# First-table matmuls of a product-key expert layer in two 64-column halves

**Profile.** The page is one execution under the profiler, slowest core; times in us unless marked ns, Lnnn a source line. Parts: engine busy times, 40 slices in busy tenths (PEclk is TensorE's granted clock), DMA queues, the critical chain, the costliest instruction groups (busy, mean ns, idle before and its releaser), DMA issues.

```text
span 3310.5 us, 73159 instructions
## 1 busy us (share of the span) xinstructions
PE 3016.2 (91%) x26660; PEld 2388.6 (72%) x26660; DVE 2774.3 (84%) x8246; ACT 736.2 (22%) x1302; POOL 597.7 (18%) x599
## 2 busy tenths in 40 slices
PE   8981047699999999999999999999999999999997
PEld 4651035588888888888888888888888888888886
DVE  5557977798889898989898988888888888888865
ACT  3540024212222222222222222222222222222210
POOL 1230000022222121212122222222222222222221
PEclk9985555899999999999999999999999999999997
DMA  5441025200000000000000000000000000000000
GB/s 154 140 132 46 0 73 172 73 1 11 11 11 11 11 11 11 11 11 11 11 11 11 11 11 11 11 12 11 12 11 12 11 11 11 11 11 11 8 8 7
DMA packets 88552, 93.42 MB, mean 28 GB/s; under 512 B 6109, under 2 KB 86910, under 8 KB 88062
## 3 DMA queue, kind: packets, MB, share of 16 engines
q1 hardware_dynamic: 88206, 88.74, 8.6%
HBM read 60.94 MB, written 27.79 MB: 27 GB/s over the span
## 4 chain that ended last, share of the span: by engine, by line
PE 80%; DVE 2%; issue 0%; ACT 0%; DVEq 0%; ACTq 0%
PE bank L1002 29%; PE bank L1025 27%; PE bank L1015 16%; PE bank L982 7%; PE bank L973 1%; DVE hot_hi L1207 1%; PE bank L992 0%; ACT dnT L1117 0%; DVE top_i L1157 0%; DVE gelh L1220 0%; DVE hot_lo L1209 0%; DVE top L1153 0%; DVE sel_i L1171 0%; DVE sel L1167 0%; DVEq L1238 0%
## 5 line engine op out<-in xcount | busy, mean ns | idle before, releaser
L1002 PE MATMUL bank<-x2T,dnT 128*128 128x256 f32 x4096 | 1011.8, 390 | 0.4 <-ACT gelh L1104 0.4
L954 POOL TENSOR_TENSOR hot_lo<-hot_lo,valsT 128x512 f32<-128x512 f32 x512 | 536.1, 1047 | 2492.5 <-DVE hot_lo L1209 2492.5
L1207 DVE TENSOR_TENSOR hot_hi<-iota,valsT 128x1024 f32<-128x1024 f32 x512 | 858.7, 1677 | 52.2 <-issue 36.7
L1025 PE MATMUL bank<-up,gelh 128*128 128x256 f32 x4096 | 896.6, 380 | 0.9 <-DVE gelh L1220 0.9
L1025 PEld LDWEIGHTS bank<-up,gelh 128*128 128x128 f32 x4096 | 779.8, 190 | 133.1 <-issue 28.7
L1002 PEld LDWEIGHTS bank<-x2T,dnT 128*128 128x128 f32 x4096 | 738.1, 190 | 111.2 <-issue 1.3
L1015 PEld LDWEIGHTS bank<-hot_lo,hot_hi 128*64 128x64 f32 x16384 | 529.5, 140 | 195.7 <-issue 178.5
L1015 PE MATMUL bank<-hot_lo,hot_hi 128*64 128x64 f32 x16384 | 600.2, 227 | 28.2 <-DVE gelh L1220 27.6
L1104 ACT ACTIVATE gelh<-bank 128x512 f32<-128x512 f32 x512 | 305.7, 597 | 938.6 <-PE bank L1002 937.9
L1220 DVE TENSOR_TENSOR gelh<-bank,gelh 128x512 f32<-128x512 f32 x512 | 347.6, 679 | 52.4 <-PE bank L1015 49.6
L1209 DVE TENSOR_TENSOR hot_lo<-offs,valsT 128x512 f32<-128x512 f32 x512 | 349.5, 683 | 0.0
(11 more groups left out here) (140 smaller groups left out, 1994.2 us busy)
## 6 DMA issues: line engine op xcount, KB each, us to landing
x_scratch<-x_sb SPq DMA_DIRECT2D x64, 256.0 KB, 2.2
xT_sb<-in_xT SPq DMA_DIRECT2D x32, 256.0 KB, 2.7
x_sb<-in_x SPq DMA_DIRECT2D x32, 256.0 KB, 2.8
x_again<-x_scratch SPq DMA_DIRECT2D x32, 256.0 KB, 2.6
x_tile<-x_scratch SPq DMA_DIRECT2D x32, 256.0 KB, 3.0
x_res<-x_scratch SPq DMA_DIRECT2D x32, 256.0 KB, 2.8
out_y<-yo SPq DMA_DIRECT2D x32, 256.0 KB, 2.2
gelh<-in_table SPq DMA_DIRECT2D x4, 1024.0 KB, 8.9
```

What stands on the lines that cost most here:

```text
L954: pool.tensor_tensor(hot_lo[:, q % BUFS], hot_lo[:, q % BUFS], valsT[:, par, 2, TQ * q:TQ * (q + 1), None].to_broadcast([P, TQ, 2 * CL]), ...
L1002: mm = pe.matmul(ps_h[q % 2][:, c, :], dnT[:, k, 2 * q + c, :], x2T[:, k, :, :].rearrange("p a t -> p (a t)"), start=(k == 0), stop=(k == ...
L1025: mm = pe.matmul(ps_out[:, a, :], gelh[:, par, c, a, :], up[:, c, :], start=(c == 0), stop=(c == CL - 1))
L1207: dve.tensor_tensor(hot_hi[:, q % BUFS], iota[:, None, 0:P].to_broadcast([P, TQ, P]), valsT[:, par, 0, some, None].to_broadcast([P, TQ, P] ...
```

**Old kernel.**

| | before |
|---|---|
| median of 3 runs | 3309.46 us |
| the profiled execution's own time | 3312.22 us |
| its span | 3310.5 us |
| PE (TensorE matmul) busy | 3016.2 us (91%) |
| PEld (TensorE weight load) busy | 2388.6 us (72%) |
| DVE (VectorE) busy | 2774.3 us (84%) |
| ACT (ScalarE) busy | 736.2 us (22%) |
| POOL (GpSimd) busy | 597.7 us (18%) |
| L1002 (`hidden`), PE | 4096 records, 1011.8 us busy |
| L1015 (`coefs`), PE | 16384 records, 600.2 us busy |
| L1025 (`output`), PE | 4096 records, 896.6 us busy |
| mean granted TensorE clock | 0.935 of full speed |

**Task.**

```python
xn = (x - mean) * jax.lax.rsqrt(var + EPS) * bn_gamma + bn_beta
q = (xn @ w_q.T).reshape(b, s, 2, NH, KD).transpose(2, 0, 1, 3, 4)
sim = jnp.einsum('pbnhd,hkpd->pbnhk', q, keys_p)          # 2 x 8 heads x 64 keys
scores, idx = jax.lax.top_k(sim, K)                       # K = 8
all_scores = (scores[0][..., :, None] + scores[1][..., None, :]).reshape(b, s, NH, K * K)
all_idx = (idx[0][..., :, None] * NK + idx[1][..., None, :]).reshape(b, s, NH, K * K)
sc, pk = jax.lax.top_k(all_scores, K)
indices = jnp.take_along_axis(all_idx, pk, axis=-1)       # 64 of the 4096 rows that can occur
wd = down[indices]
hmid = jnp.einsum('bnd,bnhkd->bnhk', inputs, wd)
hmid = jax.nn.sigmoid(sc) * jax.nn.gelu(hmid, approximate=False)
wu = up[indices]
return jnp.einsum('bnhk,bnhkd->bnd', hmid, wu)
```

**Patch.** Each matmul of `hidden`, which had 128 stationary columns and so 128 output rows, becomes two of 64 stationary columns with the same moving tile: the first writes partitions 0 to 63 of the bank, the second partitions 64 to 127. The order over `c` and `k` stays, and each half accumulates over its two `k`. The blocks of `hidden` and those of `coefs` then have stationary tiles of 128 rows by 64 columns. `output`, `score`, `turn` and `turn_vals` keep their 128 columns.

```diff
                     for c in range(2):
                         for k in range(CC):
-                            mm = pe.matmul(ps_h[q % 2][:, c, :], dnT[:, k, 2 * q + c, :],
-                                           x2T[:, k, :, :].rearrange("p a t -> p (a t)"),
-                                           start=(k == 0), stop=(k == CC - 1))
+                            for half in range(2):
+                                rows = slice(half * P // 2, (half + 1) * P // 2)
+                                mm = pe.matmul(ps_h[q % 2][rows, c, :], dnT[:, k, 2 * q + c, rows],
+                                               x2T[:, k, :, :].rearrange("p a t -> p (a t)"),
+                                               start=(k == 0), stop=(k == CC - 1))
                     mm.then_inc(h_mm, 1)
```

**Forecast.** TensorE was taken to bound the changed stretch: 0.24 us a step for alternating shapes, less 0.12 us given back, left 0.12 us in 16 steps of 31 groups, 60 to 65 us. Predicted 3247 us, range 3190 to 3305.

**Outcome.** Run time went down by 2.6%.

The changed kernel takes 3224.72 us (median of 4 runs, 3220.41 to 3226.44) against 3309.52 us. The ratio is 0.9741 with a 95% interval of 0.9724 to 0.9758: 84.8 us or 2.6% faster. The profiled execution took 3220.41 us, the fastest of the four, with a span of 3218.7 us, 91.8 us under that of before.

A forecast was written before the change was run, and what follows sets the result against it.

The forecast's parts named there:

- That TensorE bounds the steps, with 3.01 us against VectorE's 2.91: In the first-table and coefficient stretch, TensorE's 3.01 us step was taken to set the pace over VectorE's 2.91 us.
- That the two halves of a 256-wide matmul overlap: In the first-table block, the new 64-column halves were expected to overlap, though imperfectly, as the coefficient halves do.
- That at most 0.24 us a step could be removed: Alternating two shapes was priced at 0.19 us around the first-table block plus 0.05 us on the coefficient side, each step.
- Its first-table term: First-table block: 1.92 us for 8 records against 1.73 us at 0.216 each, so 0.19 us lost at its edges.
- Its coefficient term: Coefficient block: three in a row take 3.29 us, about 1.03 us for 32 records, so 0.05 us more a step.
- That 0.12 us of it would be given back at the edges and by records in alternation: In the halved first-table block, imperfect overlap was estimated to give back 0.12 us, leaving a gain of 0.12 us a step.
- The loss of 10 ns in alternation: In blocks of halves, records that alternate were said to lose some 10 ns each through imperfect overlap.
- That VectorE caps the gain at 0.15 to 0.25 us a step, but is hardly touched: VectorE's 2.91 us step was to cap the gain near 0.15 to 0.25 us, hardly touched in the likeliest case.
- That transposes and scores keep their time: The scores, transposes and output matmuls outside the changed block were expected to take as long as before.

**Why the prediction was right, and which of its terms were mis-sized.**

The main cause of the 84.8 us (3309.52 to 3224.72 us) is that in most of the 16 steps of 31 groups TensorE no longer pays for alternating twice between stationary tiles of 128x128 and 128x64. That price was 0.32 us a step. It was isolated by giving each of the two blocks either shape: 3.01 us a step with 128-column first-table matmuls and 64-column coefficients, 2.66 with 64 and 64, 3.51 with 128 and 128, 3.80 with 64 and 128. Halving the first-table matmuls beside 64-column neighbours takes 0.35 us off, beside 128-column neighbours it adds 0.29. The weight loads show where part of it went: before, the first load of each coefficient block came only with the block, after 0.33 us without a load, and after the change it runs 0.22 us ahead of the block's first matmul. The Trainium skill, "TensorEngine Tiling (Array Packing)", section Key Properties, says that changing the tiling mode drains TensorE. The trace agrees as far as these loads go; the drain itself has no row.

Point by point:

- *That TensorE bounds the steps, with 3.01 us against VectorE's 2.91*: right. With half of VectorE's largest one-hot build left out, the kernel before kept its 3.01 us a step and got only 8.5 us faster (3310.2 to 3301.67).
- *That the two halves of a 256-wide matmul overlap*: right. The block of 16 records takes 1.73 us, as long as 8 whole ones should. The halves alternate in the stream for that: with one half of the block issued wholly before the other, a step took 3.40 us in place of 2.66 and the kernel 3556 us.
- *That at most 0.24 us a step could be removed*: too low. Its first-table term was right, 1.92 us against 8 x 0.216 = 1.73. Its coefficient term was not: it took "three coefficient blocks in a row, 3.29 us" as undisturbed and got 1.03 us a block. The third of these blocks needs VectorE's product of the first one, and the loads of the kernel before show it waiting:

```profile
3230.81 1.95 PEld L1015 LDWEIGHTS bank<-hot_lo,hot_hi 128*64 128x64 f32 x64 [0.33 <-issue]
3232.92 1.04 PEld L1015 LDWEIGHTS bank<-hot_lo,hot_hi 128*64 128x64 f32 x32 [0.16 <-issue]
```

  VectorE's product ran from 3232.11 for 0.69 us, to 3232.80, and the third block's loads start at 3232.92. The first two blocks alone give (1.95 - 0.14) / 63 = 0.029 us a load, 0.92 us for 32, and the changed kernel shows 0.93. With 1.73 + 0.92 in place of 1.73 + 1.03 the sum would have been 0.36 us a step, what the early steps of a group show (3.01 - 2.66 = 0.35).
- *That 0.12 us of it would be given back at the edges and by records in alternation*: wrong. In the early steps nothing is given back (1.73 + 0.93 us), and in the comparison of the four shapes the halves by themselves come out 0.03 us ahead. The loss of 10 ns in alternation fits the same misread row: two coefficient records at 0.032 us are 0.010 more than the 0.054 of one that streams alone, but at the true 0.029 only 0.004 more. And no half works alone at an edge: the last two first-table records of a block start within 0.01 us of each other (2025.42 and 2025.43), 0.22 us before the next block starts.
- *That VectorE caps the gain at 0.15 to 0.25 us a step, but is hardly touched*: the cap was right, though no working was given for its bounds, and it is what set the result; that it is hardly touched was wrong. The first part of a group gains 2.93 us in 16 steps, 0.18 us a step. Its early steps run at 2.66 us, until the 2.0 us by which VectorE's products are ahead of the blocks that wait for them are used up, and most of the rest run at VectorE's 2.90. With half of VectorE's largest one-hot build left out of both kernels the plain steps took 2.66 us and the change was worth 137.4 us (3301.67 to 3164.31): VectorE withholds about 53 us.
- *That transposes and scores keep their time*: not quite. The three transposes in the middle of a group cost 0.28 us over a plain step before and 0.62 us after (read with VectorE's work cut), since they stand between two 64-column blocks now and bring the alternation back for one step. The first scores of a group, behind a 64-column block now, take 3.54 us in place of 3.43.

So the predicted 3247 us came from two mis-sized terms on the same side, 0.24 for 0.35 us of price and 0.12 for about 0 us given back. Put right, they give 174 us (0.35 x 16 x 31) for plain steps alone, and 137.4 us were measured with VectorE's work cut, which is about 3172 us and outside the predicted range. That the forecast came within 22 us is in part luck: the cap of VectorE, which it thought hardly touched, held the gain at 84.8.

**What to carry to other kernels.**

Blocks of small float32 matmuls that take turns on TensorE should have stationary tiles of one shape where that costs nothing: here each step with blocks of unlike shape paid 0.32 us. Which shape matters more than that they agree, since 128 columns for both made the kernel 8% slower. Before counting on the gain, compare the step with that of the engine behind it (here 2.66 against 2.90 us), and before taking a rate from a row, look at whether another engine was waited for inside it.

**What the hardware showed that had not been expected.**

- A coefficient matmul with 64 moving columns costs as much as two with 64 stationary columns and more: 16 records of 128 stationary columns took 1.73 us (0.108 us each, their weight loads leaving no gap), 32 records of 64 took 0.93 us, each between neighbours of its own shape. Of two equal amounts of arithmetic, the one in two tiles was 1.9 times as fast. That the loads set the 0.108 us is inferred from their unbroken row and was not isolated.
- The two column halves are neither one queue in order nor two free ones. With 8 records of one half and then 8 of the other, a step took 3.40 us; fully one after the other would be about 4.4, an estimate from 16 x 0.216 + 0.93, and fully side by side 2.66. The second half's records joined in with the fifth of the first, 0.87 us after it (2033.37 and 2034.24), and the next block's with the fifth of the second half: a run ahead of four records. The section Key Properties of the Trainium skill's "TensorEngine Tiling (Array Packing)" says that different tiles can execute their loads and matmuls in parallel; the trace agrees, with the limit that here they have to be near each other in the stream. Whether the limit is four records in another order too was not measured.
